# Graph rows of a perceiver block: placings and feature parts moved from VectorE to GpSimd, normalisation in one ScalarE operation, maxima joined

**Profiler page.** The page is one execution under the profiler, slowest core; times in us unless marked ns, Lnnn a source line. Parts: engine busy times, 40 slices in busy tenths (PEclk is TensorE's granted clock), DMA queues, the critical chain, the costliest instruction groups (busy, mean ns, idle before and its releaser), DMA issues. The chain is left out here.

```text
span 3623.4 us, 97846 instructions
## 1 busy us (share of the span) xinstructions
PE 2788.4 (77%) x40120; PEld 1698.5 (47%) x40312; DVE 2575.4 (71%) x5761; ACT 1681.6 (46%) x3743; POOL 1167.2 (32%) x1608
## 2 busy tenths in 40 slices
PE   0068877588767887588874788999999999998556
PEld 0034555345654466445663333555555555553342
DVE  6559888598877888688884473777777777763442
ACT  0046655366535665366551243555555555552210
POOL 1013332233313323133320231656555555540000
PEclk6568798688877789788886799999999999999757
DMA  0101111111101111111111211000000000002000
GB/s 24 32 24 43 40 33 27 35 40 38 34 18 44 41 35 34 25 42 40 32 30 32 105 35 48 26 15 15 26 15 26 15 26 15 15 3 93 12 0 31
DMA packets 65747, 114.70 MB, mean 32 GB/s; under 512 B 21163, under 2 KB 29103, under 8 KB 61622
## 3 DMA queue, kind: packets, MB, share of 16 engines
q1 hardware_dynamic: 65270, 108.12, 10.7%
HBM read 50.48 MB, written 6.13 MB: 16 GB/s over the span
## 5 line engine op out<-in xcount | busy, mean ns | idle before, releaser
L698 POOL TENSOR_TENSOR a_x<-a_sorted,a_centre 128x240 f16<-128x240 f32 (+1 forms) x768 | 429.9, 590 | 989.9 <-PE ps L925 882.5
L925 PE MATMUL ps<-a_wnei,a_x 128*32 128x128 f16 (+1 forms) x11008 | 317.0, 268 | 83.3 <-ACT a_values L758 82.2
L758 ACT COPY a_values<-ps 128x512 f32<-128x512 f32 (+2 forms) x528 | 281.3, 574 | 207.8 <-PE ps L925 206.7
L942 PE MATMUL ps<-a_fullT,a_values 128*32 128x32 f32 (+1 forms) x11008 | 301.9, 233 | 94.6 <-DVE a_fullT L1066 94.6
L942 PEld LDWEIGHTS ps<-a_fullT,a_values 128*32 128x32 f32 (+1 forms) x11008 | 280.7, 149 | 155.0 <-DVE a_fullT L1066 106.6
L1802 POOL TENSOR_SCALAR at_pr<-at_pr,at_sum 128x544 f32<-128x544 f32 x128 | 210.6, 1645 | 333.8 <-DVE at_sum L2001 333.8
L925 PEld LDWEIGHTS ps<-a_wnei,a_x 128*32 128x32 f16 x11008 | 237.2, 107 | 127.3 <-ACT a_values L758 108.2
L775 ACT ACTIVATE a_full<-a_e,g_own 128x320 f32<-128x320 f32 (+1 forms) x576 | 266.2, 530 | 31.8 <-DVE a_e L1057 31.8
L908 PE MATMUL ps<-a_apart,a_x 128*32 128x128 f16 x5504 | 162.9, 247 | 139.3 <-DMA a_apart<-a_x 80.6
L1044 DVE TENSOR_REDUCE a_e<-ps 128x160 f32<-128x480 f32 (+1 forms) x352 | 211.8, 636 | 68.4 <-PE ps L908 67.1
L1066 DVE STREAM_TRANSPOSE a_fullT<-a_full 128x1024 f32<-128x1024 f32 x192 | 217.7, 1134 | 18.9 <-ACT a_full L775 12.5
(11 more groups left out here) (479 smaller groups left out, 7251.9 us busy)
## 6 DMA issues: line engine op xcount, KB each, us to landing
a_apart<-a_x SPq DMA_DIRECT2D x768, 64.0 KB, 2.0
g_xn<-in_ctxT SPq DMA_DIRECT2D x16, 1024.0 KB, 4.9
pl_wq<-in_wq SPq DMA_DIRECT2D x8, 1024.0 KB, 6.4
po_wo<-in_wo SPq DMA_DIRECT2D x8, 1024.0 KB
e_wb<-in_e_wb SPq DMA_DIRECT2D x2, 1024.0 KB
ca_wk<-in_wk SPq DMA_DIRECT2D x1, 2048.0 KB, 12.6
ca_wv<-in_wv SPq DMA_DIRECT2D x1, 2048.0 KB, 17.6
scratch_v_lat<-pl_vout SPq DMA_DIRECT2D x8, 256.0 KB, 2.4
```

Source lines behind the costliest of these rows:

```text
L698: ins = pool.tensor_tensor(custom(x16, HD * U_MAX * h, [[HD, nu], [KNN, 3], [1, KNN]]), custom(window, F_COLS * h + at, [[3, nu], [1, 3], ...
L758: act.copy(w.values[:, q % 3, us[0] * cols:(us[-1] + 1) * cols], g.ps[:, 4 + i % 2, 0:len(us) * cols]).then_inc(s.vkept, 1)
L925: ins = pe.matmul(g.ps[HD * h:HD * (h + 1), 4 + i % 2, at:at + cols], w.x16[:, q % 2, h, u, :], w.wnei[l][:, part, h, :], start=(part == 0 ...
L942: ins = pe.matmul(g.ps[row:row + o, 6, at:at + HD], w.values[:, q % 3, slot * o:(slot + 1) * o], w.fullT[:, q % 2, HD * slot:HD * (slot + ...
```

**Starting point.**

| | us |
|---|---|
| median of three runs | 3623.65 (3617.85 to 3625.61) |
| profiled execution: its time, its span | 3625.22, 3623.4 |
| busy in the span: PE, DVE, ACT, POOL | 2788.4, 2575.4, 1681.6, 1167.2 |
| mean granted TensorE clock | 0.838 of full |
| rest of the splits on VectorE: casts of the features (L1030), subtractions (L1035, two groups), copies (L1022) | 8.7, 15.1, 12.0, 4.2 |
| normalising on VectorE, features: L1135 (two forms), L1138 (two forms) | 6.6 and 5.5, 5.7 and 4.6 |
| normalising on VectorE, output rows: L1154, L1159 | 11.7, 7.5 |

**Computes.**

```python
def _get_graph_features(feats, inds_list, perm, W_lin, b_lin, k=K):        # K = 10
    center = feats[:, :, None, :]
    for inds in inds_list:                                                  # four orders
        neigh = gather(feats, inds)
        gf = jnp.concatenate([jnp.broadcast_to(center, (B, N, k, C)), neigh - center], axis=-1)
        per_method.append(gf)
    ...
    x16 = x.astype(jnp.float16).astype(jnp.float32)
    qh = x16.reshape(B * N, k, nheads, headdim)
    scores = jnp.einsum('bihd,bjhd->bhij', qh, qh) / np.float32(np.sqrt(headdim))
    attn = jax.nn.softmax(scores, axis=-1)
    out = jnp.einsum('bhij,bjhd->bihd', attn, qh).reshape(B * N, k, total)
    fused = out @ W_lin.T + b_lin

def _instance_norm(x, axes):
    mu = x.mean(axis=axes, keepdims=True)
    var = x.var(axis=axes, keepdims=True)
    return (x - mu) / jnp.sqrt(var + 1e-05)

def _lrelu(x):
    return jnp.where(x > 0, x, 0.2 * x)
```

**Modification.** The placings of `graph_rows` (not those ahead of the loop) and the splitting of features are issued by GpSimd. The subtraction of the mean and the multiplication by the reciprocal deviation become one ScalarE operation (Identity with a scale and a bias per partition); GpSimd works out the bias (`offset`) behind the power that it already took, and VectorE keeps the leaky ReLU, one step later. In layer 1 the maxima over the neighbours of both halves of the channels are one operation instead of two.

```diff
+            def split(r):
+                if made(r) > 1:
+                    pool.wait_ge(s.gathered, made(r) - 1)
+                if layer(r):
+                    pool.wait_ge(s.turned, r % NS + 1)
+                    src = w.fn[:, r % 2]
+                else:
+                    at = ((it * NS + group(r)) & (LAT - 1)) * C_IN
+                    src = g.xnT[:, :, bass.ds(at, C_IN)]
+                for p in range(3):
+                    ins = pool.tensor_copy(w.parts[:, p], src)
+                    if p == 2:
+                        ins.then_inc(s.parts, 1)
+                        return
+                    link(ins)
+                    link(pool.tensor_tensor(w.rest[:, :, :], src, w.parts[:, p], ALU.subtract))
+                    src = w.rest[:, :, :]
...
                 if k == 4 and done is not None:
+                    l = layer(done)
                     pool.wait_ge(s.var, variances(done))
-                    pool.tensor_tensor(w.rstd[:, :], w.var[:, :], w.half[:, :], ALU.pow).then_inc(s.rstd, 1)
+                    link(pool.tensor_tensor(w.rstd[:, :], w.var[:, :], w.half[:, :], ALU.pow))
+                    pool.tensor_scalar(w.offset[:, :], w.bias[:, l:l + 1], w.meanb[:, 0:1], w.rstd[:, 0:1],
+                                       ALU.subtract, ALU.mult).then_inc(s.rstd, 1)
...
+                if step >= NQ:
+                    continue
+                if k == 0:
+                    split(r + 1)
+                    if layer(r):
+                        pool.wait_ge(s.gathered, r)
+                        pool.wait_ge(s.ranked, UNITS * ((r - NS) // 2 + 1))
+                for x, i in places(r, k):
+                    place(pool, g, w, s, x, i)
...
+            def normalise_features(r):
+                l = layer(r)
+                act.wait_ge(s.rstd, variances(r))
+                f = w.f[:, 0:2, :] if l else w.feat1[:, r % NS:r % NS + 1, :]
+                act.activation(f, w.peak[:, r % 2, 0:l + 1, 0:P], ACT.Identity, bias=w.offset[:, 0:1],
+                               scale=w.rstd[:, 0:1]).then_inc(s.linear, 1)
+
+            def finish_rows(r):
+                act.wait_ge(s.rstd, variances(r) + 1)
...
+                act.activation(w.o32[:, :], g.ps[0:32, 7, :], ACT.Identity, bias=w.offset3[:, 0:1],
+                               scale=w.r3[:, 0:1]).then_inc(s.linear3, 1)
...
-                for half in range(l + 1):
-                    if not l:
-                        link(dve.bn_stats(w.stats[:, r % 2, k, :], w.h[:, half, 0:valid(k)]))
-                    link(dve.tensor_reduce(w.peak[:, r % 2, half, 3 * U_MAX * k:3 * (U_MAX * k + nu)],
-                                           w.h[:, half, 0:nu * BLK].rearrange("p (n j) -> p n j", j=KNN), AX.X, ALU.max))
+                if not l:
+                    link(dve.bn_stats(w.stats[:, r % 2, k, :], w.h[:, 0, 0:valid(k)]))
+                link(dve.tensor_reduce(w.peak[:, r % 2, 0:l + 1, 3 * U_MAX * k:3 * (U_MAX * k + nu)],
+                                       w.h[:, 0:l + 1, 0:nu * BLK].rearrange("p a (n j) -> p a n j", j=KNN), AX.X, ALU.max))
...
-                link(dve.tensor_scalar(f, w.peak[:, r % 2, 0:l + 1, 0:P], w.bias[:, l:l + 1], w.meanb[:, 0:1],
-                                       ALU.add, ALU.subtract))
-                dve.wait_ge(s.rstd, variances(r))
-                link(dve.tensor_scalar(f, f, w.rstd[:, 0:1], None, ALU.mult))
...
+            def leak_features(r):
+                f = flat(w.f[:, 0:2, :] if layer(r) else w.feat1[:, r % NS:r % NS + 1, :])
+                dve.wait_ge(s.linear, r + 1)
+                dve.scalar_tensor_tensor(f, f, 0.2, f, ALU.mult, ALU.max).then_inc(s.f, 1)
+
+            def leak_rows(r):
+                dve.wait_ge(s.linear3, group(r) + 1)
                 dve.scalar_tensor_tensor(w.o32[:, :], w.o32[:, :], 0.2, w.o32[:, :], ALU.mult, ALU.max).then_inc(s.out, 1)
...
             for step in range(steps):
                 r, k, done = at_step(step)
                 if step < NQ:
                     shift(step)
+                if done is not None and k == 5:
+                    leak_features(done)
+                if k == 0 and r >= 2 and layer(r - 2):
+                    leak_rows(r - 2)
...
                     if k == 0:
                         keep_centre_term(r)
-                        if not layer(r + 1):
-                            features(r + 1)
-                        split(r + 1)
...
-                    for x, i in places(r, k):
-                        place(dve, g, w, s, x, i)
```

More of the change, by code:

```diff
@@ L428, in graph_layers @@
             ("rk", [P, 2, 4, DIM], BF16), ("rank", [P, NS, UNITS], F32),
-            ("fn", [P, 3, NCH, C_IN], F32), ("rest", [P, NCH, C_IN], F32), ("parts", [P, 3, NCH, C_IN], BF16),
+            ("fn", [P, 2, NCH, C_IN], F32), ("rest", [P, NCH, C_IN], F32), ("parts", [P, 3, NCH, C_IN], BF16),
             ("e", [P, 2, SLOTS, KNN], F32),
@@ L436, in graph_layers @@
             ("pivot", [P, 2, 2], F32), ("mv", [P, 2, 2], F32), ("mean", [P, 1], F32), ("meanb", [P, 1], F32),
-            ("dev", [P, 2, 2], F32), ("var", [P, 1], F32), ("rstd", [P, 1], F32), ("half", [P, 1], F32),
+            ("dev", [P, 2, 2], F32), ("var", [P, 1], F32), ("rstd", [P, 1], F32), ("offset", [P, 1], F32), ("half", [P, 1], F32),
             ("peak", [P, 2, 2, 3 * (U_ALL + 1)], F32), ("f", [P, 2, P], F32),
-            ("squares", [P, U_MAX * BLK], BF16), ("o32", [32, DIM], F32), ("st3", [32, 6], F32), ("mv3", [32, 2], F32), ("r3", [32, 1], F32))))
+            ("squares", [P, U_MAX * BLK], BF16), ("o32", [32, DIM], F32), ("st3", [32, 6], F32), ("mv3", [32, 2], F32), ("r3", [32, 1], F32), ("offset3", [32, 1], F32))))
         w.wnei = [st.enter_context(nc.sbuf_tensor(f"a_wnei{l}", [P, 2, HEADS, NCH * OUTS[l]], F16)) for l in range(2)]
@@ L445, in graph_layers @@
                        "vkept packed shifted exped normed placed attn mixed taken b7w b7r moments dev var rstd f parts "
-                       "dstep pstep held squared table0 table1 diffed ranked perm out stored")
+                       "dstep pstep linear linear3 turned held squared table0 table1 diffed ranked perm out stored")
         graph_rows(nc, g, d, w, s, 0, first=True)
@@ L466, in key_differences, with place @@
     return ins
-def place(dve, g, w, s, x, i):
+def place(eng, g, w, s, x, i):
     m, c = i // NCH, i % NCH
-    dve.tensor_scalar(w.perm[:, x, m, c, :], g.targets[:, :], w.rank[:, x, i:i + 1], None,
+    eng.tensor_scalar(w.perm[:, x, m, c, :], g.targets[:, :], w.rank[:, x, i:i + 1], None,
                       ALU.is_equal).then_inc(s.perm, 1)
@@ L716, in differences @@
                 ins.then_inc(s.x16, 1)
+            def split(r):
[15 more added lines that the diff above has]
+                    src = w.rest[:, :, :]
             if first:
+                split(0)
                 return
@@ L725, in _ @@
                 if k == 4 and done is not None:
+                    l = layer(done)
                     pool.wait_ge(s.var, variances(done))
-                    pool.tensor_tensor(w.rstd[:, :], w.var[:, :], w.half[:, :], ALU.pow).then_inc(s.rstd, 1)
+                    link(pool.tensor_tensor(w.rstd[:, :], w.var[:, :], w.half[:, :], ALU.pow))
+                    pool.tensor_scalar(w.offset[:, :], w.bias[:, l:l + 1], w.meanb[:, 0:1], w.rstd[:, 0:1],
+                                       ALU.subtract, ALU.mult).then_inc(s.rstd, 1)
                 if k == 5 and done is not None and layer(done):
                     pool.wait_ge(s.var, variances(done) + 1)
-                    pool.tensor_tensor(w.r3[:, :], w.mv3[:, 1:2], w.half[0:32, :], ALU.pow).then_inc(s.rstd, 1)
+                    link(pool.tensor_tensor(w.r3[:, :], w.mv3[:, 1:2], w.half[0:32, :], ALU.pow))
+                    pool.tensor_scalar(w.offset3[:, :], w.mv3[:, 0:1], w.r3[:, 0:1], -1.0,
+                                       ALU.mult, ALU.mult).then_inc(s.rstd, 1)
+                if step >= NQ:
[7 more added lines that the diff above has]
+                    place(pool, g, w, s, x, i)
         @block.scalar
@@ L804, in take_over @@
                     keep_sorted(r + 1)
+            def normalise_features(r):
[6 more added lines that the diff above has]
+                act.wait_ge(s.rstd, variances(r) + 1)
+                if group(r):
+                    act.wait_ge(s.stored, 16 * group(r))
+                act.activation(w.o32[:, :], g.ps[0:32, 7, :], ACT.Identity, bias=w.offset3[:, 0:1],
+                               scale=w.r3[:, 0:1]).then_inc(s.linear3, 1)
+                act.wait_ge(s.linear3, group(r) + 1)
+                act.sem_inc(s.b7r)
             if first:
@@ L810, in _ @@
             take_over(0)
-            for step in range(NQ + 2):
+            for step in range(steps):
+                r, k, done = at_step(step)
                 if 1 <= step <= NQ:
@@ L819, in _ @@
                 take_over(step + 1)
+                if k == 4 and done is not None:
```

(31 more changed lines are left out.)

**Estimate beforehand.** VectorE was taken to bound the graph rows; of 232 us taken off it, about 95 back in layer 1 and 50 in layer 0, less some 30, gave 115 us net: 3,508 us, range 3,440 to 3,595.

**Outcome.** New time over old: 0.9873, so faster.

The changed kernel takes 3578.15 us (median; 3573.95 to 3581.01) against 3624.63 us before, a ratio of 0.9873 with a 95% interval of 0.9852 to 0.9894: 46.5 us faster. The forecast was 115 us.

What follows compares the result with a forecast made beforehand.

Steps and rivals of the forecast that it cites:

- Forecast 232 us: VectorE work removed in the graph rows: placings 110.6 us, splits 26.2 and 40, normalising 41.6, joined maxima about 14.
- the estimate of 1.16 to 1.65: Time in us of one GpSimd placing, from its own 512-element (1.16) and 544-element (1.65) operations; 256 cost 300 to 420.
- VectorE as the limit: Graph rows, 260 to 1,940 us: VectorE, busy 212 of 240 us in one stretch and 183 in the next, bounds them.
- GpSimd's narrow fit: Graph rows: three placings plus four differences of 0.6 us fill about 7 us of a batch of 8.8 on GpSimd.
- way to a slower kernel: Placings at 1.65 us or more delay differences, 2.5 us in 48 batches; contention halves other gains; near 3,660 us; slower 0.09.
- 30 us allowed for these and all new waits together: Loss deducted for new waits on GpSimd and slower VectorE operations beside a busier GpSimd: some 30 us.

**Why the gain was less than half of what was forecast.**

The direction and the range of the prediction held (3,578 us in 3,440 to 3,595); its size did not: 46.5 us instead of 115. The graph rows are four iterations of eight runs each, four of layer 0 and then four of layer 1, and a run has six batches.

**The work that left VectorE was sized right, its place was not.** Forecast 232 us; by the groups of operations 226.6 us left it: placings 104.1, splits 66.2, normalising 41.6, joined maxima 14.7. A placing on GpSimd took 1.583 us, within the estimate of 1.16 to 1.65. The prediction put 120 us of the work in layer 0 and 112 in layer 1; by the recorded times of the operations it was about 82 and 143.

**The step that failed: VectorE as the limit, from which most of the saved work was to come back as time.** The prediction read stretches of 240 us, in which VectorE was busier than TensorE, and expected about 50 of 120 us back in layer 0 and 95 of 112 in layer 1. Layer 0 gave 3 us (0.8 in each of four iterations, less than single iterations scatter), layer 1 about 40 (10.1 in each of four, all of it in its first three runs). In layer 0 TensorE's work held the runs, not VectorE's. Two things were wrong with the reading.

First, the trace of the kernel before lacks 192 matmuls: 40,120 are on its page, 40,312 on that of the changed kernel, though both issue the same ones. They are all mask matmuls, which write a mask into a bank ahead of its scores (lists of TensorE's groups of before and after):

```profile
L901 PE MATMUL ps<-g_mask,g_identb 128*128 128x512 bf16 x160 | 71.7, 448 | 0.0
```

```profile
L956 PE MATMUL ps<-g_mask,g_identb 128*128 128x512 bf16 x352 | 162.0, 460 | 34.1 <-issue 31.1 <-PEq L89 2.1 <-DVE a_e L1080 0.9
```

192 at 0.448 us are 86 us. In the graph rows TensorE was recorded as busy for 1,277 us and VectorE for 1,377; with the missing ones TensorE comes to about 1,363, level with VectorE. The page of the kernel before shows the gap, since the weight loads (PEld), one a matmul, are all there:

```profile
PE 2788.4 (77%) x40120; PEld 1698.5 (47%) x40312; DVE 2575.4 (71%) x5761; ACT 1681.6 (46%) x3743; POOL 1167.2 (32%) x1608
```

In the first of the stretches the prediction read, 5,375 matmuls stand beside 5,406 weight loads; with the 31 missing ones TensorE comes to about 211 us there, against VectorE's 212.

Second, a stretch of 240 us mixes runs of layer 0 and layer 1. In layer 0 the kernel counts ranks, 16 pairs of matmuls on TensorE and 16 Sign operations on ScalarE a run. The prediction named ScalarE's half of that, as the limit of some batches, and still counted 50 us back. **That chain is the main cause of the lost gain as far as an experiment shows it:** with it left out of both kernels, the change is worth 75 us instead of 46, which is 29 of the missing 68, and layer 0 gets 7.4 us shorter an iteration instead of 0.8 (its last run 39.7 to 36.2 us, VectorE then busy for 34 of 36 us). With the chain in place, that run takes 42.4 us after the change, TensorE recorded as busy for 38.6 of them and ScalarE for 28.6, and 43.2 us before. VectorE's work there was beside the limit, and taking it away only made VectorE wait.

The mask matmuls show the same without the ranks being touched. With none, one and two of each, layer 0 of the changed kernel took 173.3, 177.4 and 180.2 us an iteration, and the change was worth 7.0, 0.8 and -2.2 us there (none: one execution of each kernel). TensorE's clock cannot be the reason there: its granted share rose from 0.73 to 0.75 and 0.78 as layer 0 got longer.

**GpSimd's narrow fit held, at a price.** The prediction had three placings and four subtractions a batch just fit on GpSimd. With the placings left out of the changed kernel it took 3,570 us, 8 us less (about 17 us in the loop), so they explain no more than 17 of the missing 68. The prediction's way to a slower kernel counts 48 batches with three placings; there are 40.

**The normalisation on ScalarE was counted as a gain of its 41.6 us of VectorE's work, and is worth nothing.** Put back on VectorE, with everything else changed, the kernel took 3,580 us, the same. In layer 1 moving it saves 3.8 us an iteration in three runs. In layer 0 it costs about 2.0: ScalarE reaches it only after the next batch's six Sign operations, and VectorE waits for it, 2.7 us in each of three runs. At the end of an iteration, where nothing overlaps, the longer chain GpSimd, ScalarE, VectorE costs 1.7 us.

**The operations that stayed on VectorE got slower by about 42 us,** half of it in each layer, against 30 us allowed for these and all new waits together. With the placings left out, 27 of the 42 are gone. The section on the hardware shows two of these operations.

**What stays open: layer 1.** Of about 143 us that left VectorE there, about 40 came back. No experiment tested it by itself; the traces show three things. In its third run VectorE's work shrank until TensorE was the busier engine (second iteration, before and after; width; busy us of PE, PEld, DVE, ACT, POOL; clock; DMA share, GB/s; the first line lacks six mask matmuls, about 2.7 us):

```profile
951.80:1006.60 54.80, 44.44 (x1019) 34.72 (x1023) 48.18 (x119) 30.77 (x77) 16.52 (x33) 0.84 0.14 34
```

```profile
926.90:978.00 51.10, 46.13 (x1015) 34.80 (x1015) 41.77 (x96) 31.56 (x79) 31.32 (x48) 0.83 0.15 36
```

The second batch of that run did not get shorter. VectorE waited for no other engine in it, before or after; two placings left it, and operations with two inputs beside a busy GpSimd took longer by about as much (VectorE's busy time is the third figure):

```profile
962.23:971.58 9.35, 7.75 (x194) 5.48 (x195) 8.71 (x21) 4.81 (x13) 2.75 (x4) 1.00 0.18 46
```

```profile
936.19:945.82 9.63, 9.38 (x235) 6.17 (x227) 9.03 (x19) 5.42 (x15) 9.34 (x11) 1.00 0.17 41
```

And in the last run of an iteration VectorE was busy for 8.2 us less, while the run kept its length (89.7 and 89.6 us): what its first five batches gained, the last one and the drain lost. TensorE's clock has a part too: its mean in the graph rows fell from 0.81 to 0.79 with the change, and with the masks doubled in both kernels it was 0.92 in the first three runs of layer 1 and the change was worth 5.2 us there instead of 10.1. How much of the missing gain that is was not separated.

**What to carry to other kernels.**

Before pricing work taken off the busiest engine, split the stage into its kinds of passes and ask in each which engine is full; an average in which one engine leads by a tenth hides passes that another one holds. Compare the number of recorded matmuls with that of weight loads before comparing busy times, since records can be missing from one line alone. An operation moved to another engine lands behind that engine's own queue: look at what stands ahead of it there, and at the drain of the loop, where each hand-over is paid in full.

**What the runs showed of the hardware.**

**More work on TensorE, less time.** The kernel before with 352 more matmuls (each mask written twice) took 3,593 us instead of 3,625, and with the 352 masks left out 3,657. The mean granted clock in the graph rows was 0.84, 0.81 and 0.75. TensorE was busy there for 1,304 us without masks and for 1,364 us with two of each, of which the masks were 310: at the lower clock the other matmuls took about 250 us more, most of the work that was left out. The run without masks is one execution. The changed kernel did not get faster with each mask written twice (3,583 us against 3,578).

**GpSimd can hold up a VectorE operation for the length of several GpSimd operations.** VectorE's subtraction of 120 elements took 0.28 us before. In the last batch of an iteration's first run it took 2.8 us after the change, in all four iterations (timelines of VectorE and GpSimd, the changed kernel; start, length, engine, line):

```profile
697.02 2.81 DVE L1084 TENSOR_TENSOR a_e<-a_e,a_rmax 128x120 f32<-128x120 f32 x1
```

```profile
693.67 3.09 POOL L472 TENSOR_SCALAR a_perm<-g_targets,a_rank 128x512 bf16<-128x512 f16 x2
696.74 2.29 POOL L698 TENSOR_TENSOR a_x<-a_sorted,a_centre 128x240 f16<-128x240 f32 x4
699.01 1.55 POOL L472 TENSOR_SCALAR a_perm<-g_targets,a_rank 128x512 bf16<-128x512 f16 x1
```

It began while GpSimd ran its four subtractions and did not end before they had. Means of that operation before, after, and after with the placings left out:

```profile
L1048 DVE TENSOR_TENSOR a_e<-a_e,a_rmax 128x120 f32<-128x120 f32 x32 | 9.0, 283 | 1.1
```

```profile
L1084 DVE TENSOR_TENSOR a_e<-a_e,a_rmax 128x120 f32<-128x120 f32 x32 | 20.8, 650 | 1.1
```

```profile
L1082 DVE TENSOR_TENSOR a_e<-a_e,a_rmax 128x120 f32<-128x120 f32 x32 | 9.1, 286 | 1.1
```

The maxima over one input (0.486 us before and after) did not slow down; operations with two inputs in SBUF did. One more is a subtraction of two elements at the end of the moments of a run of layer 1 (before, then after); after the change 12 of its 16 overlap GpSimd's four subtractions, before none did:

```profile
L1110 DVE TENSOR_TENSOR a_mv<-a_total 128x2 f32<-128x2 f32 x16 | 2.6, 161 | 0.6
```

```profile
L1145 DVE TENSOR_TENSOR a_mv<-a_total 128x2 f32<-128x2 f32 x16 | 7.1, 441 | 0.6
```

The Trainium skill, page "SBUF — State Buffer", section "Who interferes with whom", says that a VectorE instruction with two SBUF inputs contends with a GpSimd instruction that reads SBUF. This trace agrees (0.28 us became 2.8 us), and shows the wait spanning four GpSimd instructions in a row.
